# Reading x in token order on TensorE, and the value bias by a product, in the q, k, v stage of a linear attention layer

## The chip, the cores and the metric

The kernel runs on one core of a Trainium2 chip. The metric is the device time of one launch in microseconds, the median of three runs.

## What is computed

The reference is two transformer layers in one function. The changed stage lies at the head of the second attention, a causal linear attention:

```python
x = x + layernorm(ffn0)                      # the sum that the stage takes up first
qkv = layernorm(x) @ W_qkv + b_qkv           # x: 8 x 1024 tokens, 256 channels; W_qkv: 256 x 768
q, k, v = split(qkv, 3)                      # 16 heads of 16
q = elu(q * 16 ** -0.5) + 1.0001
k = elu(k) + 1.0001
o = causal_linear_attention(q, k, v)         # running sums over tokens of k v^T and of k
```

Everything is float32. Products are made of parts: each float32 operand is split into a rounded high half and a rest (`wh`, `wl`, `xh`, `xl`), and three of the four part products are added up.

## The kernel before

The program runs seven stages one after another, with all engines meeting between them. The changed one, `phase_linear_qkv`, goes over 16 blocks of 512 tokens. Token number 4 p + t of a block lies on partition p as row t (`t` = 0 to 3, `TPB` = 4), so that each partition reads 4 KB in one piece. After the transposes of `xn` the token is a column, and column t * 128 + p of `xh` is token 4 p + t: the columns are not in token order. The outputs `phi_q` and `phi_k` are wanted in token order, columns p * 4 + t. `in_order` is the view that reads such a tile in token order; it jumps 128 elements (512 bytes) from one element to the next.

The stage is a pipeline of depth three, written out by `pipeline`: in step n, block a = n is summed and normalised the first time (`yn`), block b = n - 1 gets its residual sum `x2`, the second normalisation `xn`, the transposes and the split into `xh` and `xl`, and block c = n - 2 gets its q, k and v. Each engine runs its own program in the order written; semaphores order them against each other. `take` gives back what a step has waited for.

- VectorE, per step: `x2` (L1711), statistics of b and of a (L745 to L750), the two `nmr` (L756), then for block c twice `min`/`add` on a pair of `ex` (L1727) and two products phi (L1729), the value bias into `vo` (L1735, two halves of 512 columns), and last `xl` of block b (L1743).
- ScalarE, per step: two exponentials of c (L1759), `xn` of b (L1770, four instructions), the other two exponentials, `yn` of a (L1781, four), `xh` of b (L1787), `kt` of c (L1791).
- TensorE, per step: q and k of block c, 4 x 6 products of 512 columns (L738, by `product`; the weights are stationary, `xh` and `xl` stream), the transposes of `xn` (L1817, eight), the values (4 x 6 products of 256 columns; here x is stationary), then the transposes of phi of k (L1832, eight), which need `xl` of b to be done, because both use `t_ps`.
- GpSimd, per step: two sums of loaded rows for a (L1677, L1678) and two small powers.
- The store queue (SyncE), per step: the store of `x2` and the four loads of a later block once `x2` is made (L1633 to L1642), the values once `vo` is made (L1649), and then phi of q and k and the turned k (L1652, L1653) once `kt` is made.

The phi instruction writes token order by reading both `qk` (PSUM) and `ex` (SBUF) through `in_order`.

Of the kernel before, what the change touches and what calls it, by code (L numbers as in the profile page):

```python
# [4 lines left out]
fp32 = mybir.dt.float32  # L5
# [3 lines left out]
ALU = mybir.AluOpType  # L9
# [1534 lines left out]
def phase_linear_qkv(nc, x1_d, sh_d, acc0_d, acc1_d, w_d, bqk_d, bv_d, x2_d, fq_d, fk_d, fkt_d, v_d):  # L1544
# [6 lines left out]
    with Phase(nc, "lqk") as ph:  # L1551
# [5 lines left out]
        bv = ph.sb("bv", [P, C])  # L1557
# [27 lines left out]
        bias_ready = ph.sem("bias_ready")  # L1585
        pool_chain = ph.sem("pool_chain")
# [22 lines left out]
        vo_ready = ph.sem("vo_ready")  # L1609
        x2_stored = [ph.sem(f"x2_stored{j}") for j in range(2)]  # L1610
# [18 lines left out]
        with nc.Block() as block:  # L1629
            @block.sync  # L1630
            def _(e):
# [6 lines left out]
                def stages(a, b, c):  # L1638
# [7 lines left out]
                    if c is not None:  # L1646
                        j = c[1]
                        e.wait_ge(vo_ready, 1)
                        e.dma_start(v_v[c[0], j], vo[:, j].rearrange("p f t c -> p f (t c)")).then_inc(stored[j], 16)  # L1649
# [8 lines left out]
                e.dma_start(bv[:], bv_d.rearrange("(o n) -> o n", o=1).broadcast_to((P, C))).then_inc(w_loaded, 16)  # L1658
                for j in range(2):
                    load(0, j)  # L1660
                pipeline(e, stages, 3, peeled=1)
# [31 lines left out]
            def _(e):  # L1693
# [7 lines left out]
                split_weights(e, step, wf, wh, wl)  # L1701
                e.sem_inc(pe_consts, 1)
                e.wait_ge(ones_ready, 1)
                step.close()

                def stages(a, b, c):
# [16 lines left out]
                    if c is not None:  # L1723
                        j = c[1]
                        for half in (slice(0, 2), slice(2, 4)):
                            e.wait_ge(exp_ready, half.stop)
                            step(e.tensor_scalar(ex[:, half], ex[:, half], 1.0, FE, ALU.min, ALU.add))  # L1727
                            for k in range(half.start, half.stop):
                                e.scalar_tensor_tensor(phi[:, j, k].rearrange("p (q t) -> p q t", t=TPB),  # L1729
                                                       in_order(qk[:, k]), bqk1[:, k:k + 1], in_order(ex[:, k]),  # L1730
                                                       ALU.add, ALU.max).then_inc(phi_done, 1)
                        e.wait_ge(v_ready, 1)
                        for f in range(2):
                            cols = slice(f * P, (f + 1) * P)
                            i = e.tensor_tensor(vo[:, j, f].rearrange("p t (h d) -> p t h d", d=VW)[:, :, :, 0:HD],  # L1735
                                                vp[:, :, cols].rearrange("p t (h d) -> p t h d", d=HD),
                                                bv[:, cols].rearrange("p (h d) -> p h d", d=HD).unsqueeze(1)
                                                .broadcast_to((P, TPB, NH // 2, HD)), ALU.add)
                        i.then_inc(vo_ready, 1)
                        take(e, (exp_ready, 4), (v_ready, 1))  # L1740
# [10 lines left out]
            def _(e):  # L1751
                e.wait_ge(bias_ready, 1)
                for j in range(2):
# [7 lines left out]
                def stages(a, b, c):  # L1761
# [27 lines left out]
                    if c is not None:  # L1789
                        e.wait_ge(k_turned, 1)  # L1790
                        e.activation(kt[:, c[1]], t_ps[:].rearrange("p f (t c) -> p f t c", t=TPB), ACT.Copy  # L1791
                                     ).then_inc(kt_ready, 1)
                        take(e, (qk_ready, 4), (k_turned, 1))
# [7 lines left out]
            def _(e):  # L1801
                e.wait_ge(pe_consts, 2)

                def stages(a, b, c):
                    if c is not None:
                        j = c[1]
                        e.wait_ge(xl_ready, 1)
                        for k in range(4):
                            cols = slice(k * P, (k + 1) * P)
                            product(e, qk[:, k], (lambda k: wh[:, k, cols], lambda k: wl[:, k, cols]),  # L1810
                                    (lambda k: xh[:, j, k], lambda k: xl[:, j, k]), KC).then_inc(qk_ready, 1)
# [8 lines left out]
                    if c is not None:  # L1820
                        for t in range(TPB):
                            cols = slice(t * P, (t + 1) * P)
                            i = product(e, vp[:, t], (lambda k: xh[:, j, k, cols], lambda k: xl[:, j, k, cols]),
                                        (lambda k: wh[:, k, 2 * C:3 * C], lambda k: wl[:, k, 2 * C:3 * C]), KC)
                        i.then_inc(v_ready, 1)
                    if c is not None:
# [992 lines left out]
```

## Time and profile before

| | |
|---|---|
| median of three runs | 3260.66 us (3260.47 to 3262.6) |
| profiled execution | 3258.48 us |
| its span, first to last instruction | 3256.8 us |
| outside the span | 1.7 us |
| mean granted clock of TensorE | 0.912 |
| busy: TensorE, VectorE, ScalarE, GpSimd | 2842.0, 2225.7, 1603.0, 731.5 us |
| the changed stage | 1662 to 1962 us of the span |

Busy times are those of the whole program, of which the changed stage is a tenth. The granted clock is told in shares of 2.4 GHz: 1.00 is 2.4 GHz, 0.50 is 1.2 GHz. In a time line the first number is the start in microseconds from the head of the span, the second the duration; several instructions of one kind in a row are one line with their count.

### The profile page before, as it was taken

Reading aid. Unit: us, or ns where it says so; the run is one execution under the profiler, and the core shown is the slowest. Engines: PE = TensorE matmul, PEld = TensorE weight load, DVE = VectorE, ACT = ScalarE, POOL = GpSimd, SP = SyncE. Lnnn points to the kernel's source line nnn. Section 1 sums busy time; section 2 is a strip of 40 time slices with the busy share of each in tenths; the row PEclk is TensorE's granted clock in tenths of the full one; section 3 lists DMA queues with packets and bytes.
Section 4 is the critical chain, followed back from the end, with each engine's and each line's share of the span. In section 5 each row is a group of like instructions: output and inputs, shape, how many; then the busy total and the mean of one; then the engine's idle time right before and its main releaser. Section 6 shows DMA issues by size and latency. Waiting matters only on the chain. (4 is left out here: it accounts for less than half of the span.)

```text
span 3256.8 us, 59136 instructions
## 1 busy us (share of the span) xinstructions
PE 2842.0 (87%) x20033; PEld 2062.9 (63%) x20033; DVE 2225.7 (68%) x6134; ACT 1603.0 (49%) x2446; POOL 731.5 (22%) x882
## 2 busy tenths in 40 slices
PE   7959999999999387689947777998399999999998
PEld 6834444444444276578836664555388888888887
DVE  6768999999997388663338883444466666666664
ACT  3506777777777244333325544544244444444443
POOL 1022222222222133247744422222000000000000
PEclk9959999999999666699968888999699999999999
DMA  6984556666662377648857867653432424243331
GB/s 244 330 153 83 108 115 112 112 112 116 112 110 65 127 270 269 214 138 225 221 165 269 296 228 228 183 162 100 132 99 74 122 65 117 78 102 92 90 86 46
DMA packets 342662, 485.87 MB, mean 149 GB/s; under 512 B 58832, under 2 KB 203248, under 8 KB 342384
## 3 DMA queue, kind: packets, MB, share of 16 engines
q1 hardware_dynamic: 331776, 468.94, 52.1%
q0 software_dynamic: 10240, 14.16, 2.3%
q8 instruction: 85, 1.39, 0.2%
q10 hardware_dynamic: 496, 0.84, 0.1%
q14 instruction: 65, 0.53, 0.1%
HBM read 278.77 MB, written 204.53 MB: 148 GB/s over the span
## 5 line engine op out<-in xcount | busy, mean ns | idle before, releaser
L551 ACT ACTIVATE att_pr<-att_e_ps 128x1024 f32<-128x1024 f32 (+2 forms) x640 | 567.3, 938 | 203.8 <-PE att_e_ps L603 203.8
L579 PE MATMUL att_m_ps<-att_ks,att_qs 63*128 63x512 f32 (+3 forms) x1536 | 465.9, 433 | 40.2 <-PEq L41 31.7
L513 DVE CUSTOM_DVE_ANT_0 att_kept<-att_m_ps,att_causal 128x256 f32<-128x256 f32 (+3 forms) x1024 | 448.5, 488 | 50.3 <-DVEq L41 21.9
L579 PEld LDWEIGHTS att_m_ps<-att_ks,att_qs 63*128 63x128 f32 x1536 | 234.3, 189 | 370.6 <-DVE att_mx L516 148.5
L492 POOL TENSOR_SCALAR_AFFINE_SELECT att_pr<-att_pr 128x256 f32<-128x256 f32 (+1 forms) x384 | 181.4, 485 | 698.0 <-PEq L594 694.5
L516 DVE TENSOR_REDUCE att_mx<-att_m_ps 128x1 f32<-128x512 f32 x512 | 323.3, 684 | 21.5 <-PE att_m_ps L579 17.5
L623 PE MATMUL att_o_ps<-att_pr,att_vs 128*32 128x512 f32 (+3 forms) x3072 | 328.7, 501 | 3.7 <-issue 2.0
L2604 ACT ACTIVATE fin_hh<-fin_hid 128x512 fp32r<-128x512 f32 x192 | 121.4, 632 | 399.8 <-DVE fin_hid L2450 302.2
L603 PE MATMUL att_e_ps<-att_qs,att_ks 64*128 64x512 f32 (+3 forms) x1536 | 269.1, 376 | 6.7 <-ACT att_pr L551 3.3
L2343 POOL TENSOR_TENSOR fin_rs<-fin_ve,fin_mhalf 128x4 f32<-128x4 f32 x48 | 48.4, 1007 | 928.6 <-POOLq L41 928.6
L2446 DVE TENSOR_TENSOR fin_hid<-fin_gate,fin_u_ps 128x512 f32<-128x512 f32 x192 | 131.5, 685 | 136.4 <-ACT fin_gate L2598 82.9
L738 PE MATMUL fin_f_ps<-fin_fhd,fin_hh 128*128 128x256 f32 x768 | 219.5, 286 | 0.2 <-DVE fin_hl L2465 0.2
L738 PE MATMUL fin_f_ps<-fin_fhd,fin_hl 128*128 128x256 f32 x768 | 216.3, 282 | 0.0
L738 PE MATMUL fin_f_ps<-fin_fld,fin_hh 128*128 128x256 f32 x768 | 216.2, 282 | 0.0
L2465 DVE TENSOR_TENSOR fin_hl<-fin_hid,fin_hh 128x512 fp32r<-128x512 f32 x192 | 132.5, 690 | 104.5 <-ACT fin_hh L2604 100.8
L1949 DVE TENSOR_TENSOR lin_am<-lin_a_ps,lin_tri 128x512 f32<-128x512 f32 x128 | 88.5, 692 | 143.5 <-PE lin_a_ps L2032 143.5
L603 PEld LDWEIGHTS att_e_ps<-att_qs,att_ks 64*128 64x128 f32 x1536 | 150.1, 187 | 38.8 <-ACT att_pr L551 13.5
L738 PE MATMUL fin_u_ps<-fin_xh,fin_fhu 128*128 128x512 f32 x384 | 153.0, 398 | 0.0
L738 PE MATMUL fin_g_ps<-fin_xh,fin_fhg 128*128 128x512 f32 x384 | 152.5, 397 | 0.0
L738 PE MATMUL fin_g_ps<-fin_xh,fin_flg 128*128 128x512 f32 x384 | 151.9, 396 | 0.0
L738 PE MATMUL fin_u_ps<-fin_xh,fin_flu 128*128 128x512 f32 x384 | 151.6, 395 | 0.0
L738 PE MATMUL fin_u_ps<-fin_xl,fin_fhu 128*128 128x512 f32 x384 | 151.5, 394 | 0.0
(332 smaller groups left out, 6921.2 us busy)
## 6 DMA issues: line engine op xcount, KB each, us to landing
fin_raw<-weights SPq DMA_DIRECT2D x32, 1024.0 KB, 9.6
att_qs<-q_high SPq DMA_DIRECT2D x128, 128.0 KB, 5.2
att_ks<-k_high SPq DMA_DIRECT2D x128, 128.0 KB, 6.5
attended<-att_ot SPq DMA_DIRECT2D x64, 256.0 KB, 8.5
acc<-att_zero SPq DMA_DIRECT2D x64, 256.0 KB, 2.2
moe_w<-w SPq DMA_DIRECT2D x128, 128.0 KB, 3.4
lqk_a<-acc SPq DMA_DIRECT2D x32, 512.0 KB, 6.0
attended<-lin_ot SPq DMA_DIRECT2D x32, 512.0 KB, 3.7
```

What stands on the lines that cost most here:

```text
L492: e.affine_select(out=blk, in_=blk, compare_op=ALU.is_ge, fill=0.0, base=0, pattern=lead + [[1, P]], channel_multiplier=-1).then_inc(maske ...
L513: e.tensor_tensor_reduce(kept[:, n % MBUF, 0:w], m_ps[:, n % MBUF, 0:w], causal[:, BLK - w:], 1.0, -3e38, ALU.add, ALU.max, mx[:, h, at, q ...
L516: e.reduce_max(mx[:, h, at, q:q + 1], m_ps[:, n % MBUF, 0:w], AX.X).then_inc(m_free, 1)
L551: e.activation(out, src, ACT.Exp).then_inc(exp_done, 1)
L579: e.matmul(m_ps[:, (2 * i + n) % MBUF, 0:w], qs[rows, j, p, q * P:(q + 1) * P], ks[rows, j, p, h * BLK:h * BLK + w], start=True, stop=True ...
L603: i = e.matmul(e_ps[:, s % 2, n, m * w:(m + 1) * w], ks[rows, j, p, k * P:(k + 1) * P], qs[rows, j, p, (h + 1) * BLK - w:(h + 1) * BLK], s ...
L623: i = e.matmul(o_ps[32 * hd:32 * hd + 32, BLK - w:BLK], vs[:, j, k, hd * VW:hd * VW + 32], pr[:, u % NPR, hd // 2, hd % 2, 0:w], start=k = ...
L738: i = e.matmul(out, a, b, start=first and n == 0, stop=last and n == len(terms) - 1, **kw)
L1949: e.tensor_tensor(am[:, n % 2, 0:F // 2].rearrange("p (r h) q -> p r h q", h=2), a_ps[:, 0:2, 0:2 * P].rearrange("p r (h q) -> p r h q", h=2),
L2446: product_ = e.tensor_tensor(hid[:, c % 2], gate[:, c % 2], u_ps[:, c % 2], ALU.mult)
L2465: e.tensor_tensor(hl[:, c % 3], hid[:, c % 2], hh[:, c % 3].bitcast(fp32), ALU.subtract).then_inc(hl_ready, 1)
L2604: e.activation(hh[:, c % 3], hid[:, c % 2], ACT.Copy).then_inc(hh_ready, 1)
```

## The change

Four things are changed in `phase_linear_qkv`:

- TensorE streams `xh` and `xl` through `in_order` in the products of q and k. The result stands in token order in `qk`, the exponentials in token order in `ex`, and the phi instruction on VectorE reads and writes in straight order.
- The value bias is added in PSUM: for each two of the four tiles t, one product of a two-row matrix of ones with the two rows of the bias (its rounded half and its rest, both halves written twice side by side for the two tiles, 512 columns). The six products of a tile add to it.
- ScalarE instead of VectorE takes the values from PSUM to `vo`, two copies, between `xh` and `kt`. As `vp` now has another reader, TensorE waits for `v_read`, raised by the store queue once `vo` is done.
- At the start, VectorE makes the two rows of the bias and the ones, and the store queue moves the rest of the bias to the second partition; the bias is loaded to two partitions instead of 128.

```diff
-        bv = ph.sb("bv", [P, C])
+        bv = ph.sb("bv", [2, 2, C])
+        bvs = ph.sb("bvs", [2, 2, C], f32r)
+        bvl = ph.sb("bvl", [1, 2, C], f32r)
+        onef = ph.sb("onef", [2, P])
+        one = ph.sb("one", [2, P], f32r)
...
@@ store queue @@
                         e.wait_ge(vo_ready, 1)
+                        e.sem_inc(v_read, 1)
                         e.dma_start(v_v[c[0], j], vo[:, j].rearrange("p f t c -> p f (t c)")).then_inc(stored[j], 16)
...
-                e.dma_start(bv[:], bv_d.rearrange("(o n) -> o n", o=1).broadcast_to((P, C))).then_inc(w_loaded, 16)
+                e.dma_start(bv[:], bv_d.rearrange("(o u n) -> o u n", o=1, u=1).broadcast_to((2, 2, C))).then_inc(w_loaded, 16)
                 for j in range(2):
                     load(0, j)
+                e.wait_ge(bias_low, 1)
+                e.dma_start(bvs[1:2].bitcast(fp32), bvl[:].bitcast(fp32)).then_inc(bias_moved, 16)
...
@@ VectorE @@
                 split_weights(e, step, wf, wh, wl)
+                step(e.tensor_copy(bvs[:], bv[:]))
+                step(e.tensor_tensor(bvl[:], bv[0:1], bvs[0:1].bitcast(fp32), ALU.subtract))
+                e.sem_inc(bias_low, 1)
+                step(e.memset(onef[:], 1.0))
+                step(e.tensor_copy(one[:], onef[:]))
                 e.sem_inc(pe_consts, 1)
-                e.wait_ge(ones_ready, 1)
...
-                                e.scalar_tensor_tensor(phi[:, j, k].rearrange("p (q t) -> p q t", t=TPB),
-                                                       in_order(qk[:, k]), bqk1[:, k:k + 1], in_order(ex[:, k]),
-                                                       ALU.add, ALU.max).then_inc(phi_done, 1)
-                        e.wait_ge(v_ready, 1)
-                        for f in range(2):
-                            cols = slice(f * P, (f + 1) * P)
-                            i = e.tensor_tensor(vo[:, j, f].rearrange("p t (h d) -> p t h d", d=VW)[:, :, :, 0:HD],
-                                                vp[:, :, cols].rearrange("p t (h d) -> p t h d", d=HD),
-                                                bv[:, cols].rearrange("p (h d) -> p h d", d=HD).unsqueeze(1)
-                                                .broadcast_to((P, TPB, NH // 2, HD)), ALU.add)
-                        i.then_inc(vo_ready, 1)
-                        take(e, (exp_ready, 4), (v_ready, 1))
+                                e.scalar_tensor_tensor(phi[:, j, k], qk[:, k], bqk1[:, k:k + 1], ex[:, k], ALU.add,
+                                                       ALU.max).then_inc(phi_done, 1)
+                        take(e, (exp_ready, 4))
...
@@ ScalarE, between xh and kt @@
+                        e.wait_ge(v_ready, 1)
+                        for f in range(2):
+                            cols = slice(f * P, (f + 1) * P)
+                            i = e.activation(vo[:, c[1], f].rearrange("p t (h d) -> p t h d", d=VW)[:, :, :, 0:HD],
+                                             vp[:, :, cols].rearrange("p t (h d) -> p t h d", d=HD), ACT.Copy)
+                        i.then_inc(vo_ready, 1)
...
@@ TensorE @@
                 e.wait_ge(pe_consts, 2)
+                e.wait_ge(bias_moved, 16)
+                e.sem_inc(v_read, 1)
...
-                                    (lambda k: xh[:, j, k], lambda k: xl[:, j, k]), KC).then_inc(qk_ready, 1)
+                                    (lambda k: in_order(xh[:, j, k]), lambda k: in_order(xl[:, j, k])), KC
+                                    ).then_inc(qk_ready, 1)
...
+                        e.wait_ge(v_read, 1)
                         for t in range(TPB):
+                            if t % 2 == 0:
+                                e.matmul(vp[:, t:t + 2], one[:], bvs[:], start=True, stop=False)
                             cols = slice(t * P, (t + 1) * P)
                             i = product(e, vp[:, t], (lambda k: xh[:, j, k, cols], lambda k: xl[:, j, k, cols]),
-                                        (lambda k: wh[:, k, 2 * C:3 * C], lambda k: wl[:, k, 2 * C:3 * C]), KC)
+                                        (lambda k: wh[:, k, 2 * C:3 * C], lambda k: wl[:, k, 2 * C:3 * C]), KC,
+                                        first=False, last=t % 2 == 1)
                         i.then_inc(v_ready, 1)
+                        take(e, (v_read, 1))
```

## Rows read from the trace of the kernel before

**Rows 1.** Busy time by stretch: us, busy us (instructions) of each engine, clock, DMA, GB/s

```profile
core 0: us, PE busy (x) PEld busy (x) DVE busy (x) ACT busy (x) POOL busy (x), PEclk, DMA share, GB/s
1698.00:1954.00 256.00, 199.57 (x1016) 167.63 (x1016) 221.02 (x448) 135.64 (x216) 103.43 (x56) 0.87 0.71 262
```

**Rows 2.** Time line of VectorE over one block

```profile
1795.64 1.22 DVE L1743 TENSOR_TENSOR lqk_xl<-lqk_t_ps,lqk_xh 128x1024 fp32r<-128x1024 f32 x1
...
1804.91 0.69 DVE L1727 TENSOR_SCALAR lqk_ex<-lqk_ex 128x1024 f32<-128x1024 f32 x1
1805.64 2.21 DVE L1729 SCALAR_TENSOR_TENSOR lqk_phi<-lqk_qk,lqk_bqk,lqk_ex 128x512 f32<-128x512 f32 x2
...
1810.52 1.28 DVE L1735 TENSOR_TENSOR lqk_vo<-lqk_vp,lqk_bv 128x512 f32<-128x512 f32 x2
1811.72 1.22 DVE L1743 TENSOR_TENSOR lqk_xl<-lqk_t_ps,lqk_xh 128x1024 fp32r<-128x1024 f32 x1
```

**Rows 3.** Time line of VectorE: `xl` of the second and of the last two blocks

```profile
1715.09 1.21 DVE L1743 TENSOR_TENSOR lqk_xl<-lqk_t_ps,lqk_xh 128x1024 fp32r<-128x1024 f32 x1
...
1924.68 1.21 DVE L1743 TENSOR_TENSOR lqk_xl<-lqk_t_ps,lqk_xh 128x1024 fp32r<-128x1024 f32 x1
...
1939.40 1.21 DVE L1743 TENSOR_TENSOR lqk_xl<-lqk_t_ps,lqk_xh 128x1024 fp32r<-128x1024 f32 x1
```

**Rows 4.** Time line of ScalarE in the block of rows 2

```profile
1802.51 0.69 ACT L1759 ACTIVATE lqk_ex<-lqk_qk,lqk_bqk 128x512 f32<-128x512 f32 x1 [0.71 <-PE lqk_qk L738]
...
1806.96 2.07 ACT L1781 ACTIVATE lqk_yn<-lqk_a,lqk_nmr,lqk_rs 128x256 f32<-128x256 f32 x4
1808.93 1.01 ACT L1787 ACTIVATE lqk_xh<-lqk_t_ps 128x1024 fp32r<-128x1024 f32 x1
```

**Rows 5.** Time line of TensorE: products of q and k, transposes of phi

```profile
1799.22 0.63 PE L738 MATMUL lqk_qk<-lqk_xh,lqk_wl 128*128 128x512 f32 x1
1799.65 0.63 PE L738 MATMUL lqk_qk<-lqk_xh,lqk_wh 128*128 128x512 f32 x1
...
1801.85 0.39 PE L738 MATMUL lqk_qk<-lqk_xl,lqk_wh 128*128 128x512 f32 x1
1802.08 0.40 PE L738 MATMUL lqk_qk<-lqk_xh,lqk_wl 128*128 128x512 f32 x1
...
1812.99 1.24 PE L1832 MATMUL lqk_t_ps<-lqk_ident,lqk_phi 128*128 128x128 f32 x8 [3.76 <-DVE lqk_xl L1743]
1813.98 0.48 PE L738 MATMUL lqk_qk<-lqk_xh,lqk_wh 128*128 128x512 f32 x1
```

**Rows 6.** TensorE by stretch: us, busy us (instructions), granted clock, DMA share, GB/s

```profile
1798.20:1800.50 2.30, 2.30 (x7) 0.50 0.03 9
1801.40:1805.10 3.70, 3.70 (x17) 1.00 1.02 384
1812.95:1813.95 1.00, 0.96 (x8) 1.00 1.00 390
```

**Rows 7.** Lines by form: busy us, mean ns of one, idle before

```profile
L1729 DVE SCALAR_TENSOR_TENSOR lqk_phi<-lqk_qk,lqk_bqk,lqk_ex 128x512 f32<-128x512 f32 x64 | 69.4, 1127 | 1.1
L216 DVE TENSOR_TENSOR qkv_ol<-qkv_qk,qkv_oh 128x512 fp32r<-128x512 f32 x64 | 41.4, 684 | 9.5 <-ACT qkv_oh L243 9.5
L1735 DVE TENSOR_TENSOR lqk_vo<-lqk_vp,lqk_bv 128x512 f32<-128x512 f32 x32 | 20.5, 682 | 0.0
L1992 ACT ACTIVATE lin_am<-lin_a_ps 128x512 f32<-128x512 f32 x128 | 76.6, 598 | 134.7 <-PE lin_a_ps L2032 133.5
```

**Rows 8.** Weight loads of the two kinds of transposes: ns min/median/max

```profile
L1832 PEld LDWEIGHTS lqk_t_ps<-lqk_ident,lqk_phi x128: 195/218/231, 1716.4 to 1953.6; 128*128 128x128 f32 x128
L1817 PEld LDWEIGHTS lqk_t_ps<-lqk_ident,lqk_xn x128: 137/141/226, 1692.3 to 1934.8; 128*128 128x128 f32 x128
```

**Rows 9.** Time lines of GpSimd and VectorE: the sum and its statistics

```profile
1811.70 2.36 POOL L1677 TENSOR_TENSOR lqk_a<-lqk_a 128x1024 f32<-128x1024 f32 x1 [6.95 <-DMA lqk_a<-shared]
...
1817.53 1.41 DVE L745 BATCH_NORM_STATS2 lqk_st<-lqk_a 128x6 f32<-128x256 f32 x4
```

**Rows 10.** Time line: the first product of q and k, the first of the final stores

```profile
1697.87 0.79 PE L738 MATMUL lqk_qk<-lqk_xh,lqk_wh 128*128 128x512 f32 x1 [3.44 <-DVE lqk_xl L1743]
...
1955.05 0.37 SPq L1652 DMA_DIRECT2D phi_q<-lqk_phi  x1
```

More of the change, by code:

```diff
@@ L1585, in phase_linear_qkv @@
         bias_ready = ph.sem("bias_ready")
+        bias_low = ph.sem("bias_low")
+        bias_moved = ph.sem("bias_moved")
         pool_chain = ph.sem("pool_chain")
@@ L1609, in phase_linear_qkv @@
         vo_ready = ph.sem("vo_ready")
+        v_read = ph.sem("v_read")
         x2_stored = [ph.sem(f"x2_stored{j}") for j in range(2)]
@@ L1752, in _ @@
                 e.wait_ge(bias_ready, 1)
+                e.wait_ge(ones_ready, 1)
                 for j in range(2):
@@ L1792, in stages @@
                                      ).then_inc(kt_ready, 1)
-                        take(e, (qk_ready, 4), (k_turned, 1))
+                        take(e, (qk_ready, 4), (v_ready, 1), (k_turned, 1))
                 pipeline(e, stages, 3)
```

## The prediction

> **What bounds the kernel now.** I read the page first (which engine is busy in which slice), then the stretch of the changed stage by itself, then the time lines of VectorE, ScalarE and TensorE over one block, and last the lines and tiles for prices. The stage is one of seven and lasts 256 us of steady work; in it VectorE is busy for 221 us, TensorE for 200, ScalarE for 136, GpSimd for 103, at a mean granted clock of 0.87 [rows 1]. So VectorE is the fullest engine, and the time line of one block shows what that means: it runs from one `xl` to the next with hardly a gap. From 1795.64 to 1811.72 is one period; in it a phi product pair takes 2.21 us, the `min`/`add` ahead of it 0.73 from start to start, the two value copies 1.28 [rows 2]. From the second `xl` (1715.09) to the fifteenth (1924.68) there are 13 periods, 209.59 / 13 = 16.12 us each, and a last, shorter one of 14.72 [rows 3].
>
> ScalarE is not far behind: in that block `yn` starts at 1806.96, `xh` follows 1.97 us later and ends at 1809.94, 1.8 us before VectorE comes to `xl`, which reads it [rows 2, 4]. TensorE starts the K transposes 0.05 us after `xl`, eight in 0.99 us, and then 24 products of 512 columns. Those start every 0.43 us while the clock is at its lower level (granted 0.50, 1.2 GHz) and every 0.23 us at the upper one (granted 1.00, 2.4 GHz) [rows 5, 6]. It is cold at the head of each block because it had nothing to do while it waited for `xl`. So today TensorE has room, and VectorE does not.
>
> **What the change takes from VectorE.** A phi product costs 1127 ns where a 512-column instruction that reads PSUM in the same jumping order, but SBUF in straight order, costs 684 (the first stage's `ol`) and the value copy 682 [rows 7]. So PSUM read in token order is free for VectorE, and it is `ex`, read from SBUF with a jump of 512 bytes per element, that nearly doubles the price. Read straight, a pair goes from 2.21 to about 1.3 us: 1.8 us per block. The value copies leave too, 1.2 us. VectorE alone would then need 16.12 - 3.0 = 13.1 us.
>
> **What it puts elsewhere.** ScalarE gets two copies of 512 columns, 0.60 us each [rows 7]. They stand behind `xh` and ahead of `kt`, and `kt` waits for transposes that wait for `xl`; the copies run beside `xl` and cost nothing. Without that cover they would cost 1.2 us per block. TensorE gets two products per block of 512 columns over two rows, 2 x 0.23 = 0.47 us, in the value stage that ends before `xl`; hidden as long as TensorE waits for `xl`, else 0.47 us per block. Its new wait for `v_read` is raised by the store queue on the way to a store of the previous block, long past. At the start VectorE gets four instructions (two over 512 columns, two short ones, under 2 us) while it would wait for GpSimd's first sum, and the store queue one small transfer behind a wait for them; behind it stands the first x2 store, which waits for a later step of VectorE. I cost both at nothing, and at 2 us if that cover fails.
>
> **The step that decides.** The jump of 512 bytes does not go away: it moves to TensorE, whose 24 products per block now stream `xh` and `xl` in token order. The trace has no such product, so its price is bounded from both sides. Below: nothing, 0.23 us. Above: VectorE's pace on the very same order, 1.1 us for 512 elements, half of the pair's 2.21 [rows 2]. Between stand the only jumping reads of TensorE: the weights of the K transposes, taken from phi every 16 bytes. Their load lasts 218 ns at the median, a contiguous one of the same shape 141 [rows 8], and eight of them go by in 0.99 us at the upper clock, 0.124 us per 128 elements, or 0.495 for 512 [rows 5]. And VectorE's own ratio, an element per two cycles where a straight read takes one, would make 0.23 into 0.47. I take 0.47, with 0.43 (the pace of the cold rows, one column per two cycles of the upper clock) and 0.495 as the near bounds.
>
> The row of `ex` says that a jumping read of SBUF costs VectorE nearly double [rows 7]. The Trainium skill, "Advanced Engine Details and Errata", section "SBUF Cachelines", says why this would hold here too: SBUF is read in 16-byte lines, two hits per line are needed for full speed, and a new line with each access is penalised. The trace agrees with it on VectorE; taken as one hit where two are needed, it makes half speed, the same 0.47 and the same sum as below, and without it the free read of the first rival would give 3240 us.
>
> **The new chain, from one `xl` to the next.** With 24 x 0.47 = 11.28 us of products, `ex` of the fourth quarter comes late, and behind it on ScalarE stand, in program order, `yn` and `xh`, and behind `xh` the next `xl`. Term by term: 0.05 to the transposes, 0.99 for them, 11.28, then 0.25 from the last product's slot to its result (it lasts 0.40 in a slot of 0.23, and a hop of 0.06 to 0.08) [rows 5]; exponential 0.69, `yn` 1.97, `xh` 1.01 [rows 4]; 0.05 and `xl` 1.22 [rows 2]. Without the products 6.23, with them 17.51 us. VectorE is ready earlier: after the exponential it needs 0.73 + 1.3, against 2.98 for `yn` and `xh`. The clock will stay up, as TensorE then rests only about a microsecond per block: two times 0.99 for transposes (those of `xn` are no dearer), 11.28, 24 value products of half the columns at half of 0.23 (2.8), and 0.47 make 16.5 of 17.5. So no cold price is added.
>
> Sum against the profiled execution. Thirteen periods: 13 x (17.51 - 16.12) = +18.1. The first period starts with `qk` at 1697.87 [rows 10]: + 11.28 + 0.25 + 0.69 + 1.97 + 1.01 + 0.05 = 1713.1 for the second `xl`, before it was 1715.09: -2.0. The last period has no `yn`, VectorE's 0.73 + 1.3 stands there instead: 0.05 + 0.99 + 11.28 + 0.25 + 0.69 + 0.05 + 2.03 + 1.2 = 16.5 against 14.72: +1.8. The last block: the final stores start 14.4 us after the last `xl` ends (1955.05 against 1940.61) [rows 3, 10]; after, products end at 12.3, value products and bias (2.8 + 0.47) at 15.6, ScalarE's two copies at 17.05 and `kt`, as long as `xh`, at 18.1: +3.7. Together +21.6: 3258.48 + 21.6 = 3280. The median of the runs before lies 2.2 us above the profiled one, so 3281 as a median. At 0.43 per product the same sum gives +6 (3264), at 0.495 +31 (3290).
>
> **Rivals.** First, the other side: TensorE takes the token order at its full 0.23 us. For it: the weight loads read every 16 bytes and still go by at 0.124 us each, and a reader of straight rows cannot tell whether its port had room left. Then `xl` is no longer VectorE's to set (13.1 us). ScalarE's `xh` would be next and allow an `xl` every 14.3 us (1809.94 - 1796.86, and 0.05 + 1.22) [rows 2, 4], but the loads come in ahead of it: GpSimd's two sums start when the third load lands, after 6.95 us of idling for it, and VectorE takes up the statistics of the sum at 1817.53, as soon as it is done [rows 9]. That loop closes over two periods: 20.6 us from an `xl` end through `kt`, the queued stores and loads and the sums to the statistics (1796.86 to 1817.53, in a period of 16.1 and its 4.6), then 9.8 us to the next `xl` end by ScalarE's chain: 30.4 / 2 = 15.2 us per period. 13 x -0.95 = -12, about -3 in the first period, -2 in the last, nearly nothing behind: -17 to -18, 3240; down to 3230 if the loads speed up and only the 14.3 hold. It decides against my forecast as long as a product stays under (16.12 - 6.23) / 24 = 0.41 us.
>
> Second: TensorE reads at VectorE's 1.1 us. For it: it is the same order, the same memory. Against it: the weight loads, at 0.124 us for 128, are twice as quick as that would allow. The period would be 6.23 + 26.4 = 32.6: 13 x 16.5, and by the terms above 13, 17 and 19 for the first and the last period and the end: +264, 3522 us.
>
> Third: the price is halved but the gain is eaten exactly, between 0.41 and 0.43 per product: within a few us of no change. It is the narrow edge of the first case rather than a mechanism.
>
> **Numbers.** Half speed, 0.43 to 0.50: 0.57, of which 0.05 lies within 0.2%. Free or nearly so: 0.25. Clearly dearer than 0.50: 0.18. About 0.2% (6.5 us) is what a measurement of this kernel can tell from no change. So faster 0.23, same 0.08, slower 0.69; likeliest 3281, its own range 3263 to 3294. To leave out no more than 2 in 10 the range reaches to the free read and leaves the dear one out: 3236 to 3294.
>
> **What the changed profile would show.** Right: `qk` products starting every 0.43 to 0.50 us at a granted clock of 1.00; phi at 0.68; the period near 17.5 us, with VectorE waiting for `xh` ahead of `xl`, ScalarE waiting for the fourth `qk`, and no DMA wait on GpSimd that matters. Wrong: products still every 0.23, TensorE waiting for `xl`, period near 15; or products near 1 us. It would also be wrong if the two-row products, or the copies into rows of 17, cost several times what the 512-column rows say.

## The result and the profile after

The change makes the kernel faster, by about 0.3 to 0.4%: 3249.56 us as the median of 20 runs (3239.16 to 3262.64), against 3259.07 for 20 runs of the kernel before beside them; ratio 0.9973, 95% interval 0.9962 to 0.9983. The same kernel run again in the first set of experiments gave 0.9961 (0.9945 to 0.9977). The profiled execution took 3243.09 us. I had forecast a slower kernel, 3281 us; the measured time lies in the stated range, on the side of the first rival.

A stretch of the steady work (busy us and instructions of each engine, clock, DMA share, GB/s), as [rows 1] of before; it leaves out the first 3 us of it and the last 2:

```profile
1694.00:1926.00 232.00, 216.67 (x1036) 154.65 (x1035) 177.74 (x415) 151.91 (x247) 101.29 (x55) 0.98 0.79 289
```

From the first product of q and k to the first of the final stores it is 237.3 us (1690.69 to 1928.00) where before had 257.2, so 20 us shorter. VectorE's share fell from 0.86 to 0.77, TensorE's rose from 0.78 to 0.93, and the granted clock from 0.87 to 0.98. The starts of `xl` in the second, fifteenth and last block, as [rows 3]:

```profile
1704.61 1.23 DVE L1748 TENSOR_TENSOR lqk_xl<-lqk_t_ps,lqk_xh 128x1024 fp32r<-128x1024 f32 x1 [0.74 <-ACT lqk_xh L1793]
...
1900.04 1.23 DVE L1748 TENSOR_TENSOR lqk_xl<-lqk_t_ps,lqk_xh 128x1024 fp32r<-128x1024 f32 x1 [0.73 <-ACT lqk_xh L1793]
...
1911.96 1.22 DVE L1748 TENSOR_TENSOR lqk_xl<-lqk_t_ps,lqk_xh 128x1024 fp32r<-128x1024 f32 x1
```

13 periods in 195.43 us, 15.03 each, where before had 16.12. The products that the forecast hung on, TensorE in one block, and the clock in that stretch:

```profile
1796.27 1.23 PE L1852 MATMUL lqk_t_ps<-lqk_ident,lqk_phi 128*128 128x128 f32 x8 [0.78 <-DVE lqk_xl L1748]
...
1799.02 0.45 PE L738 MATMUL lqk_qk<-lqk_xh,lqk_wh 128*128 128x512 f32 x1
1799.30 0.45 PE L738 MATMUL lqk_qk<-lqk_xl,lqk_wh 128*128 128x512 f32 x1
1799.58 0.45 PE L738 MATMUL lqk_qk<-lqk_xh,lqk_wl 128*128 128x512 f32 x1
```

```profile
1798.20:1803.80 5.60, 5.60 (x21) 3.81 (x20) 4.66 (x20) 1.98 (x4) 4.23 (x3) 1.00 0.94 353
```

At granted 1.00 one starts every 0.28 us (0.27 in other blocks), where straight order took 0.23 [rows 5, 6]: a fifth more, not the 0.47 of the forecast. VectorE and ScalarE in that block, as [rows 2, 4]:

```profile
1794.99 1.23 DVE L1748 TENSOR_TENSOR lqk_xl<-lqk_t_ps,lqk_xh 128x1024 fp32r<-128x1024 f32 x1 [0.74 <-ACT lqk_xh L1793]
1796.13 2.68 DVE L1725 TENSOR_TENSOR lqk_x<-lqk_x,lqk_yn 128x1024 f32<-128x1024 f32 x1
...
1804.53 0.16 DVE L756 SCALAR_TENSOR_TENSOR lqk_nmr<-lqk_mv,lqk_rs 128x4 f32<-128x4 f32 x1 [0.99 <-POOL lqk_rs L1696]
...
1805.38 1.41 DVE L1743 SCALAR_TENSOR_TENSOR lqk_phi<-lqk_qk,lqk_bqk,lqk_ex 128x512 f32<-128x512 f32 x2
...
1809.70 1.23 DVE L1748 TENSOR_TENSOR lqk_xl<-lqk_t_ps,lqk_xh 128x1024 fp32r<-128x1024 f32 x1 [0.74 <-ACT lqk_xh L1793]
```

```profile
1803.57 2.07 ACT L1776 ACTIVATE lqk_xn<-lqk_x,lqk_nmr,lqk_rs 128x256 f32<-128x256 f32 x4 [1.96 <-DVE lqk_nmr L756]
...
1806.69 2.07 ACT L1787 ACTIVATE lqk_yn<-lqk_a,lqk_nmr,lqk_rs 128x256 f32<-128x256 f32 x4
1808.66 1.01 ACT L1793 ACTIVATE lqk_xh<-lqk_t_ps 128x1024 fp32r<-128x1024 f32 x1
1810.24 1.08 ACT L1799 ACTIVATE lqk_vo<-lqk_vp 128x512 f32<-128x512 f32 x2 [0.57 <-PE lqk_vp L738]
```

VectorE now waits for `xh` ahead of `xl`, which it did not before, and ScalarE waits for VectorE's `nmr` ahead of `xn`: the order of work goes around over both. Behind `nmr` stands GpSimd's sum, which waits for its load in each block, as in [rows 9]:

```profile
1795.37 2.36 POOL L1687 TENSOR_TENSOR lqk_a<-lqk_a 128x1024 f32<-128x1024 f32 x1 [5.60 <-DMA lqk_a<-shared]
...
1810.51 2.36 POOL L1687 TENSOR_TENSOR lqk_a<-lqk_a 128x1024 f32<-128x1024 f32 x1 [6.02 <-DMA lqk_a<-shared]
```

The sum holds VectorE up in two ways. In 3 of the 13 periods VectorE waits 2.3 us for it ahead of the statistics of the sum, as the first rival has it. In the other ten it is `x2` (L1725) that grows: alone it takes 1.21 us, and where it starts while a sum is running it ends 1.08 to 1.09 us after that sum, so that it takes 2.4 to 3.4 us. Here the sum ends at 1797.73 and `x2` at 1798.81. The kernel before shows the same in 12 blocks (1.5 to 2.9 us), so a part of VectorE's busy time there was waiting.

The changed lines by form (busy us, mean ns of one, idle before them), to be read against [rows 7]:

```profile
L738 PE MATMUL lqk_qk<-lqk_xl,lqk_wh 128*128 128x512 f32 x128 | 57.6, 450 | 0.0
L1743 DVE SCALAR_TENSOR_TENSOR lqk_phi<-lqk_qk,lqk_bqk,lqk_ex 128x512 f32<-128x512 f32 x64 | 45.1, 746 | 1.1
L1799 ACT ACTIVATE lqk_vo<-lqk_vp 128x512 f32<-128x512 f32 x32 | 17.4, 596 | 19.3 <-PE lqk_vp L738 19.3
L1839 PE MATMUL lqk_vp<-lqk_bvs,lqk_one 2*128 2x512 f32 x32 | 16.3, 510 | 0.0
```

phi went from 1127 to 746 ns, and ScalarE's copies cost what its other copies of 512 columns cost.

**Where the time went.** In the profiled executions the stage lasted 299.9 us before and 280.0 after (from its first instruction to that of the next stage). The sum of before, with its own terms, accounts for this: 13 x (15.03 - 16.12) = -14.2; the first period, from the first product at 1690.69 to 1704.61, 13.9 against 17.2, -3.3; the last 11.9 against 14.7, -2.8; the final stores 14.8 against 14.4 us behind the last `xl`, +0.4; together -19.9. The kernel as a whole gained only 9 to 13 us. The missing part lies in the stage behind, linear attention, which the change does not touch: 308.8 us before, 319.4 after in these two traces. The runs below come back to it.

### The profile page after: what moved, and what is told of

It reads as the page before. It is cut to its first block and busy times, and to the rows that moved or that the text cites. A ratio compares the mean times of both kernels' runs of the same rounds, so it can differ in the third digit from the quotient of the medians.

```text
span 3241.3 us, 59238 instructions
## 1 busy us (share of the span) xinstructions
PE 2861.6 (88%) x20065; PEld 2045.0 (63%) x20065; DVE 2187.0 (67%) x6106; ACT 1621.5 (50%) x2478; POOL 732.1 (23%) x882
## 5 line engine op out<-in xcount | busy, mean ns | idle before, releaser
L516 DVE TENSOR_REDUCE att_mx<-att_m_ps 128x1 f32<-128x512 f32 x512 | 323.2, 684 | 21.0 <-PE att_m_ps L579 17.1
L603 PEld LDWEIGHTS att_e_ps<-att_qs,att_ks 64*128 64x128 f32 x1536 | 150.4, 188 | 39.0 <-ACT att_pr L551 14.8
L738 PE MATMUL fin_g_ps<-fin_xl,fin_fhg 128*128 128x512 f32 x384 | 151.3, 394 | 0.0
```

What stands on the lines that cost most here:

```text
L516: e.reduce_max(mx[:, h, at, q:q + 1], m_ps[:, n % MBUF, 0:w], AX.X).then_inc(m_free, 1)
L603: i = e.matmul(e_ps[:, s % 2, n, m * w:(m + 1) * w], ks[rows, j, p, k * P:(k + 1) * P], qs[rows, j, p, (h + 1) * BLK - w:(h + 1) * BLK], s ...
L738: i = e.matmul(out, a, b, start=first and n == 0, stop=last and n == len(terms) - 1, **kw)
```

## The experiments

Stages of the profiled executions in us, the slot from one product of q and k to the next at the upper clock, the mean of the 13 periods, and how often TensorE stands still in linear attention with nothing its rows show to wait for (more than 4.2 us from one score mask to the next):

| kernel | slot | period | q, k, v stage | linear attention | stops |
|---|---|---|---|---|---|
| before, 3 traces | 0.233 | 16.12 to 16.37 | 300 to 304 | 307 to 315 | 2 |
| after, 3 traces | 0.27 to 0.28 | 14.98 to 15.25 | 279 to 281 | 319 to 320 | 4 |
| order_only | 0.27 to 0.28 | 15.39 | 286 | 312 | 2 |
| values_only | 0.23 | 15.27 | 284 | 316 | 4 |
| ex_turned | 0.23 | 15.61 | 284 | 315 | 4 |
| late_qk | 0.27 to 0.28 | 17.29 | 321 | 317 | 2 |
| step16 | 0.461 | 17.21 | 317 | 315 | 4 |
| jump_fresh | 0.483 | 17.74 | 326 | 322 | 4 |
| step8 | 0.454 | 17.02 | 315 | 319 | 4 |
| xh_first | 0.27 to 0.28 | 15.03 | 280 | 314 | 4 |
| loads_first | 0.27 to 0.28 | 14.54 | 274 | 326 | 4 |
| loads_xh | 0.27 to 0.28 | 13.95 | 266 | 324 | 4 |
| after_warm | 0.27 to 0.28 | 15.03 | 279 | 309 | 2 |
| after_pad | 0.27 to 0.28 | 15.18 | 283 | 313 | 2 |
| before_warm | 0.233 | 16.40 | 304 | 320 | 2, long |
| loads_xh_warm | 0.27 to 0.28 | 13.73 | 263 | 307 | 2 |

**The parts, and the jump taken elsewhere.** `order_only` is before with token order on TensorE and the straight phi; `values_only` is after without them. `ex_turned` streams x straight and lets ScalarE, in the exponential, take the jump, from PSUM (phi on VectorE then reads `qk` from PSUM in token order too, and `ex` straight):

```diff
-                    e.activation(ex[:, k], qk[:, k], ACT.Exp, bias=bqk[:, k:k + 1]).then_inc(exp_ready, 1)
+                    e.activation(ex[:, k].rearrange("p (q t) -> p q t", t=TPB), in_order(qk[:, k]), ACT.Exp,
+                             bias=bqk[:, k:k + 1]).then_inc(exp_ready, 1)
```

The changed kernel run again: 

> The changed kernel once more, timed and traced. Its first trace has the stage at 279.9 us against 300.0 before, 20.1 us less, but the next stage, the linear attention, at 315.5 us against 304.8, with a stretch of 30.7 us at the lower clock where there were 13.7. Theory L1: that stretch differs from one execution to the next whatever the kernel, so here the attention stage lies anywhere between 300 and 316 us, while the changed stage repeats at 280 within 2 us. Theory L2: the change makes the next stage slower by itself, about 10 us, so that it is near 315 again. In both the time is 5 to 16 us below the kernel before.

order_only: 

> The kernel before with the token order on TensorE alone: the value bias and the value copies stay on VectorE. Theory A: phi pairs at 1.41 instead of 2.21 us save 1.6 us of VectorE per block; VectorE still sets the period, with no wait for xh, at 14.3 + 1.2 = 15.5 us against 16.1: stage about 290 us. Theory B, or a half-speed order: 16.5 us or more per block, stage 305 us or more.

values_only: 

> The changed kernel with x in straight order on TensorE and phi by the jumping reads of VectorE as before: the bias product and the copies on ScalarE alone. Theory A: VectorE loses 1.2 us per block, 14.9 us, and the chain to xh allows 15.0: stage 283 to 287 us, so that the two halves of the change each give most of the gain and do not add up. Rival: the halves add up, then this one gives 20 us less the gain of the token order alone. If two bias products or the copies were on the path, 292 us or more.

ex_turned: 

> The changed kernel with TensorE reading x in straight order again; instead ScalarE's exponential reads qk (PSUM) in token order and writes ex straight, and VectorE reads qk in token order and ex straight. Theory A: the token order costs TensorE only 0.05 us per product (0.28 against 0.23) and TensorE has room for it, as ScalarE's chain from nmr to xh sets the period; then this kernel's stage takes the same 280 us within 3 us, with products every 0.23 us and TensorE idle longer ahead of xl. Theory B: the dearer products are on the path after all; then the stage is 24 x 0.05 = 1.2 us per block shorter, 262 us. If PSUM in token order is not free after all, the exponential (0.69) or phi (0.7) is longer and the stage longer by up to 2 us per block.

Ratios: again 0.9961 (0.9945 to 0.9977), order_only 0.9958 (0.9942 to 0.9974), values_only 0.9975 (0.9959 to 0.9992), ex_turned 0.9957 (0.9938 to 0.9975). None can be told from the others. Either half alone brings the period to 15.39 or 15.27, and the two do not add up. In `order_only` and `values_only` VectorE still comes to `xl` without a wait for `xh`; what it now waits for is GpSimd's sum, 0.36 and 0.95 us a block at the mean (`after` 0.54, `ex_turned` 1.14, before none). A streaming price of 0.23 (ex_turned) or 0.28 (after) makes no difference to the time; the bound is elsewhere. The exponential that reads PSUM in token order took 678 ns at the mean, in straight order 680; phi took 746 with either order of its PSUM read.

**Is the chain of the forecast real?** `late_qk` adds four products ahead of each quarter, 16 to the 24:

```diff
+                            for n in range(4):
+                                e.matmul(qk[:, k], wh[:, n % KC, cols], in_order(xh[:, j, n % KC]), start=True, stop=True)
```

> The changed kernel with four more products in token order ahead of the six of each quarter of q and k (they are overwritten, the result is the same): 40 instead of 24 products of about 0.28 us per block, 11.2 us, as much as 24 products of 0.47 us would have been. It asks whether only the price in the prediction was wrong, or its sum too. Theory A (only the price): the chain is as the prediction had it, 6.23 + 11.2 = 17.4 us per block, VectorE waiting for xh, ScalarE for the fourth quarter; stage 315 to 322 us against 280. Rival: the chain itself is wrong and TensorE has more room than it says; then the period stays at 15 to 16 us and the stage under 300 us.

Its time was 3283.16 us (one run) and its period 17.29. The forecast's own formula, 6.23 + products, gives 6.23 + 40 x 0.28 = 17.4. ScalarE in one block, with the exponential of the fourth quarter waiting for its products and `yn` and `xh` behind it:

```profile
1827.44 0.69 ACT L1765 ACTIVATE lqk_ex<-lqk_qk,lqk_bqk 128x512 f32<-128x512 f32 x1 [1.55 <-PE lqk_qk L738]
1828.03 2.07 ACT L1787 ACTIVATE lqk_yn<-lqk_a,lqk_nmr,lqk_rs 128x256 f32<-128x256 f32 x4
1830.00 1.01 ACT L1793 ACTIVATE lqk_xh<-lqk_t_ps 128x1024 fp32r<-128x1024 f32 x1
```

The chain was priced rightly; the price of the product was not. A rival stands close by: TensorE's own work, which is busy 17.2 of 17.3 us in such a block. Its K transposes start 0.055 us after `xl` in every block, so it is `xl` that they wait for, but TensorE's last value product starts only 0.24 us ahead of them in all blocks but the first. The forecast had given it about a microsecond of rest; one term that it had too low is the bias product, 0.42 us from its start to the next one's instead of 0.23.

Three more traces, for the spread of the stages, of before (twice) and after: 

> The kernel before, traced once more, for the linear attention stage that follows. L1: its time at the lower clock in that stage (23.9 us in the first trace, stage 304.8) differs from one execution to the next; anything from 300 to 316 us. L2: it repeats near 305, and the changed kernel's 315 is the change's own.

> As before2, a third trace of the kernel before. L1: the three attention stages spread over 5 us or more; L2: they lie within 3 us of each other and at least 6 us below those of the changed kernel.

> A third trace of the changed kernel. The first two had the changed stage at 280.0 and 281.4 us, and in the attention stage twice 10.2 + 30.7 us at the lower clock. L1: this one is at another place within 300 to 316 us; L2: 315 again.

They took 3264.05, 3252.11 and 3244.57 us. Over three traces each, the stage gained 302.2 - 280.1 = 22 us, and linear attention lost 319.5 - 310.3 = 9. The three of before spread over 8 us in linear attention, the three of after over less than 1: neither of the two theories holds for both kernels.

**What sets the period now.** `loads_first` lets the store queue issue the loads and the values one step ahead of the stores that wait for `kt` (its pipeline is one step deeper), `xh_first` puts `xh` ahead of `yn` on ScalarE, `loads_xh` does both:

```diff
-                pipeline(e, stages, 3, peeled=1)
+                pipeline(e, stages, 4, peeled=1)
...
+                    if d is not None:
+                        j = d[1]
+                        e.wait_ge(kt_ready, 1)
```

xh_first: 

> The changed kernel with xh ahead of yn in ScalarE's program, so that xl no longer waits behind yn (1.97 us). If ScalarE's chain alone sets the 15.0 us, the period falls by 0.74 us, the time that VectorE waited for xh, to 14.3 (stage 270). If the loop of loads, sums and statistics sets it together with that chain, as the first rival of the prediction has it, only half of that is gained, 14.6 to 14.8 (stage 275), and VectorE then waits for GpSimd's sum.

loads_first: 

> The changed kernel with the store queue's order turned: the loads of the next block are issued ahead of the three stores of phi and the turned k, instead of behind them. The loads land about 4 us earlier (three transfers of 512 KB at about 1.4 us each). If the loop of loads sets the period, then VectorE never waits for the sum, the two values between which the period alternates fall together, and the period is ScalarE's chain alone, 14.3 us: stage 270. If it does not, the stage stays at 280 us.

loads_xh: 

> Both: loads ahead of the stores, and xh ahead of yn. Neither the loads nor ScalarE's chain bind then; VectorE's own work is left, 13.3 to 13.8 us per block, stage 258 to 265 us, 15 us or more below the changed kernel's. Rival: the transfers themselves bind (4.7 MB per block at the 390 GB/s of the busiest stretches is 12 us, at 310 it is 15): then the period stays at 14.5 or above.

Alone, `xh_first` left the period at 15.03 (3242.71 us, one run), which neither case of its expectation had: VectorE no longer waits for `xh`, and waits 1.49 us a block for GpSimd's sum instead of 0.54. `loads_first` brought it to 14.54, ratio 0.996 (0.994 to 0.9979), and both together to 13.95, ratio 0.9926 (0.99 to 0.9953). GpSimd's idle time for its load, twelve blocks of `after` and then of `loads_first`:

```profile
L1687 POOL TENSOR_TENSOR lqk_a<-lqk_a 128x1024 f32<-128x1024 f32 x12 | 30.6, 2554 | 71.9 <-DMA lqk_a<-shared 71.9
```

```profile
L1690 POOL TENSOR_TENSOR lqk_a<-lqk_a 128x1024 f32<-128x1024 f32 x12 | 32.2, 2683 | 31.9 <-DMA lqk_a<-shared 31.9
```

In `loads_first` VectorE no longer waits for the sum, though its `x2` still takes about 2.5 us beside it, and the chain over ScalarE is next (the rival put it at 14.3, it came out at 14.54); only then does the order of `xh` and `yn` count.

**Why token order is cheap on TensorE.** Three kernels stream x in other orders: steps of 16 bytes (`step16`), token order's 512-byte jumps but 16 bytes on after four of them (`jump_fresh`), steps of 8 bytes (`step8`). The columns of q and k then come out in another order, which nothing puts right, so that their times alone are read; each is of one run.

```diff
-    in_order(xh[:, j, k])
+    xh[:, j, k].rearrange("p (q t) -> p t q", t=TPB)            # step16
+    xh[:, j, k].rearrange("p (t q r) -> p r q t", t=TPB, r=4)   # jump_fresh
+    xh[:, j, k].rearrange("p (q r) -> p r q", r=2)              # step8
```

step16: 

> The changed kernel with another jumping order in the streamed x: every fourth column, 16 bytes from one element to the next, four times over (the columns of q and k then stand in a wrong order; only the time is read). It asks what the price of a jump is made of. Theory P1: any jump out of the 16-byte line costs the same, 0.27 to 0.28 us per product as with 512 bytes. P2: the weights' row in the prediction (0.124 us per 128 elements at 16 bytes) does hold for the stream too, and 512 bytes are cheaper: 0.43 to 0.50. P3: 16 bytes are free, 0.23. The stage stays at 280 us for P1 and P3 and is about 310 us for P2.

jump_fresh: 

> The changed kernel, but the 24 products of q and k stream x with jumps of 512 bytes through four tokens, then 16 bytes on instead of 4, so that no 16-byte line is met again for 128 elements; the columns of q and k come out in another order. Token order meets the same four lines in 16 elements in a row, and its slot is 0.275 us; a step of 16 bytes, which meets none again, 0.461. If the price is that of elements per line while the line is at hand, this run's slot is 0.46, the period 17.2 us and the time some 3280 us. If a 512-byte jump is cheap in itself and a 16-byte step is what is dear, the slot stays at 0.23 to 0.28, the period at 15, the time at 3240 to 3250.

step8: 

> The changed kernel, but the products of q and k stream x in steps of 8 bytes (every other element, then the others); the columns of q and k come out in another order. If two elements per 16-byte line in a row are enough for full speed, the slot is 0.23 us, the period near 14.9 and the time 3235 to 3250. If any step over one element is charged, the slot lies between 0.28 and 0.46: at 0.35 the period is 14.6 by the chain and stays with the loads at 15, so that the time tells nothing and the slot alone does.

TensorE in `step16`, `jump_fresh` and `step8`, each at a granted clock of 1.00:

```profile
1835.34 0.66 PE L738 MATMUL lqk_qk<-lqk_xh,lqk_wl 128*128 128x512 f32 x1
1835.80 0.66 PE L738 MATMUL lqk_qk<-lqk_xh,lqk_wh 128*128 128x512 f32 x1
```

```profile
1839.32 0.68 PE L738 MATMUL lqk_qk<-lqk_xh,lqk_wh 128*128 128x512 f32 x1
1839.80 0.68 PE L738 MATMUL lqk_qk<-lqk_xl,lqk_wh 128*128 128x512 f32 x1
```

```profile
1830.46 0.65 PE L738 MATMUL lqk_qk<-lqk_xh,lqk_wh 128*128 128x512 f32 x1
1830.91 0.65 PE L738 MATMUL lqk_qk<-lqk_xl,lqk_wh 128*128 128x512 f32 x1
```

Half speed exists: 0.461, 0.483 and 0.454 us. Times were 3281.68, 3295.94 and 3279.32 us, and the forecast's formula gives their periods: 6.23 + 24 x 0.461 = 17.3 (measured 17.21), 17.8 (17.74), 17.1 (17.02). `jump_fresh` has the same 512-byte jumps as token order and pays in full, so the distance is not what makes token order cheap. What sets the two apart is that token order comes back to the same four 16-byte pieces for sixteen elements in a row, and `jump_fresh` meets none again for 128. That TensorE holds several such pieces at hand is the reading that fits; it was not shown by itself, and how many it would hold was not tried. The Trainium skill, "Advanced Engine Details and Errata", section "SBUF Cachelines", asks for at least two hits on a 16-byte line. The runs agree where each access opens a new line (0.461, 0.483); two hits in a row were not enough here (`step8`, 0.454), and four that come in turn among four lines nearly were (0.28).

**The other part of the gain.** The table shows 2 or 4 stops in linear attention. Before, TensorE stands 3.91 us at the head of the loop ("issue": its rows show nothing that it waits for); after, 3.96 us and then once more in the next group of products, and both again later in the stage. TensorE of before, then of after:

```profile
2046.63 0.63 PE L2056 MATMUL lin_o_ps<-lin_am,lin_vs 128*17 128x128 f32 x16
2051.17 1.24 PE L2032 MATMUL lin_a_ps<-lin_qx,lin_fk 32*128 32x256 f32 x8 [3.91 <-issue]
```

```profile
2025.23 0.82 PE L2052 MATMUL lin_a_ps<-lin_qx,lin_fk 32*128 32x256 f32 x8 [3.96 <-issue]
...
2028.45 1.23 PE L2052 MATMUL lin_a_ps<-lin_qx,lin_fk 32*128 32x256 f32 x6
2030.50 1.22 PE L2052 MATMUL lin_a_ps<-lin_qx,lin_fk 32*128 32x256 f32 x2 [0.82 <-issue]
```

A chunk of scores takes 2.06 us at the upper clock and 3.6 at the lower. With the second stop it takes 5.6, 2 us lost, twice; and from the first mask to the last the lower clock lasts 54 us instead of 34 in these two traces (20 / 3.6 chunks x 1.57 = 8.6 us more). Together about 13, where 299.6 - 288.7 = 11 were lost. Over three traces each the same sum gives 11 (53.5 us of the lower clock against 37.1), where 299.5 - 290.2 = 9 were lost. The number of stops alone does not fix the stage: `before2`, with two, spent 47 us at the lower clock and took 315 us. 24 added products at the head of that stage, whose result is overwritten, in after once full and once 2 columns wide, and in before full, tell work from mere instructions:

```diff
+                e.wait_ge(masks_ready, 1)
+                for n in range(24):
+                    e.matmul(a_ps[:, 0, 0:P], tri[:], tri[:], start=True, stop=True)         # after_warm, before_warm
+                    e.matmul(a_ps[:, 0, 0:2], tri[:], tri[:, 0:2], start=True, stop=True)    # after_pad
```

after_warm: 

> The changed kernel with 24 added products of the constant mask at the head of the linear attention stage, where TensorE waits 10 us for the loads; their result is overwritten. In three traces of the changed kernel that stage lasts 319 to 320 us, in three of the kernel before 307 to 315, and the difference goes with the time at the lower granted clock in it. If the clock is what gives part of the gain back, the first low stretch of the stage, 31 us in the changed kernel and mostly spent on products, ends 5 to 10 us sooner, the stage comes to about 315 and the ratio to the kernel before to 0.994 to 0.995. If the stage is longer for another reason (its loads, its products), it stays at 319 and the ratio at 0.996 to 0.997, or gets worse by what the added products delay, up to 5 us.

before_warm: 

> The kernel before with the same 24 added products at the head of the linear attention stage. If its low stretches there are as long as those of the changed kernel on the average and were short by chance, the products help as much: 3 to 6 us, ratio 0.998 to 0.999. If the kernel before comes into the stage in a better state of the clock, there is less to help: ratio 1.000, stage 307 to 310.

after_pad: 

> The changed kernel with the same 24 added products at the head of the linear attention stage, but of 2 columns each: as many instructions, next to no work. In the traces of every kernel with the added bias products on TensorE the loop of that stage stands still twice at each of its two jumps, for about 4 us and 10 us later for about 2 us more; the kernel before, the one with token order alone and the one with the 24 full products stand still once at each. If where TensorE's code lies is what decides, the second stops go away here too, the stretch from the first to the last score mask comes from 299.5 to 289 to 294 us and the ratio to the kernel before to 0.994 to 0.996. If it was the work of the full products on the clock, the second stops stay, the stretch stays at 299 and the ratio at 0.996 to 0.997.

`after_warm` gave 0.9947 (0.993 to 0.9964) and `after_pad` 0.9945 (0.9924 to 0.9966), where after itself had 0.9973 and 0.9961: the second stops are gone in both, and no work is needed for it. The first of the two stops that are left in `after_pad`, and that of `before_warm`, which was expected to gain or stay and became slower, 1.0063 (1.0042 to 1.0083):

```profile
2033.06 1.24 PE L2052 MATMUL lin_a_ps<-lin_qx,lin_fk 32*128 32x256 f32 x8 [3.81 <-issue]
```

```profile
2057.03 0.81 PE L2032 MATMUL lin_a_ps<-lin_qx,lin_fk 32*128 32x256 f32 x4 [8.91 <-issue]
```

The same 24 instructions take a stop away in one kernel and lengthen it from 3.91 to 8.91 us in the other (20 us in all, of which its one trace, 11 us longer in linear attention than the first one of before, shows about half). So these stops hang on how many instructions of TensorE lie ahead, not on what they do. `late_qk` fits this too: it has the bias products and further products besides, and two stops, which the expectation of `after_pad` overlooks.

The traces also say what TensorE stands still for. The profile lists packets of 16 KB on a DMA queue, q8, that it calls `instruction`, some 8 us apart. In the 20 traces, each of the 38 stops of 3.7 to 4.4 us at the loop's head has one such packet inside it, and each of the two of `before_warm` (8.9 and 9.9 us) has two. TensorE goes on 1.3 to 1.7 us after the last of them has ended; the second stops of 0.8 to 1.4 us end 1.2 to 1.6 us after one as well. In before the packet runs from 2048.52 to 2049.60 and TensorE goes on at 2051.17; in `before_warm` the packets run to 2050.27 and 2055.69 and it goes on at 2057.03. The queue within the stop (packets, MB, share of 16 engines), before and then `before_warm`:

```profile
q8 instruction: 1, 0.02, 1.8%
```

```profile
q8 instruction: 2, 0.03, 1.4%
```

So TensorE waits for its code there. The profile does not name the engine that a packet is for; this rests on the times. My expectation that the clock alone was behind it fell.

**The quickest version.** loads_xh_warm: 

> The quickest kernel so far, loads_xh (0.9926, its linear attention stage 303.7 us from the first to the last score mask, with the second stops), with the 24 full products. If they do here what they did in the changed kernel, the stretch comes to about 290, and the ratio to 0.989 to 0.991. If the effect is bound to where the code lies and that is another place here, the stretch can stay as it is or get longer, ratio 0.992 or above.

It took 3219.79 us, ratio 0.9875 (0.9855 to 0.9896), and beats both kernels, with a q, k, v stage of 263 us and a linear attention of 307.

## Why the prediction was wrong, step by step

- **What bounds the kernel before** held: with either half of VectorE's load gone (`order_only`, `values_only`) the period fell. The reading of VectorE as full passed over that its `x2` was held up by GpSimd's sum.
- **What the change takes from VectorE** held nearly: the pair went to 1.41 us where 1.3 was said, the copies left, and VectorE began to wait.
- **What it puts elsewhere** held: the copies run beside `xl`, 0.60 us each; the bias products are hidden, though each takes 0.42 us where 0.23 was said; the statistics at the start still wait 5 us for GpSimd's first sum.
- **The step that decides failed.** "I take 0.47" was the price of a streamed product in token order; it is 0.27 to 0.28. The rows I leaned on, the weights taken every 16 bytes [rows 8], were a sound witness for another order: `step16` streams at 0.461. Token order differs in the one thing the argument passed over, that it meets each 16-byte piece four times in a row of sixteen elements, and `jump_fresh`, where it does not, costs 0.483. VectorE's dearer price on the very same order [rows 7] did not carry over to TensorE, and it was not double: 1127 ns against the 746 of the straight read, half as much again.
- **The new chain** held: put 0.28 into it and it gives 12.9 us, so that it no longer sets the period; put 0.461 or 0.483 into it and it gives the periods measured in `step16` and `jump_fresh`. The clock stayed up, as said. TensorE's own work there lay within 0.2 us of the period, not a microsecond below it.
- **The first rival** is what came, near enough: it had the product at 0.23, not 0.28, but the difference is not on the path (`ex_turned`). It said 15.2 us per period by the loads, measured 15.03, and 14.3 for the chain it named next, measured 14.54 in `loads_first`, which shows that the loads were in the way. That the sum would hold up `x2`, and not the statistics alone, it did not see, so its 15.2 is partly luck. Its -17 to -18 for the stage was -19.9. As a median it said 3240; the kernel gave 3249.56, because about half of the gain was lost again in linear attention, which no case had foreseen. That the measured time lies within the stated range is owed to this rival alone; the mechanism forecast would not have led there.
- **The break-even** stated for it, 0.41 us, lies between 0.28 (faster) and 0.454 (slower) as run.

## What to carry to other kernels

Before a strided read is priced by another strided read, compare how often each comes back to the same 16 bytes, and then how each engine takes it: the same order cost half as much again on VectorE and a fifth more on TensorE. When an engine's load is taken off, look for the loop that closes next, here loads held up in a queue behind a store's wait; moving them, with one step of ScalarE, gained as much again. Compare the stages that were not touched, too: a few instructions more on one engine moved the stops of another stage and took back about half of the gain.

## What the runs showed of the hardware

- 512 streamed columns on TensorE at the upper clock: straight 0.233 us, token order over four rows 0.273 to 0.283, steps of 8, 16 bytes and fresh 512-byte jumps 0.454, 0.461, 0.483.
- PSUM read in token order costs neither VectorE nor ScalarE anything (exponential 678 against 680 ns); SBUF read so costs VectorE 1127 instead of 746 ns.
- TensorE stops for 3.7 to 9.9 us at the head of the linear attention loop, with one or two 16 KB packets of the `instruction` queue inside the stop; 24 instructions more ahead of it change the stops. Around such a stop the granted clock falls to 0.50 and stays there for 10 to 31 us.
- A sum of 1024 columns on VectorE takes 1.21 us alone; started while GpSimd's sum of as many columns runs, it ends 1.08 to 1.09 us after that sum.
- A product over two rows and 512 columns takes 0.42 us on TensorE, at the upper clock, from its start to the next one's.
